# Reordering an eight-core transformer kernel: scores between selections, residual and side products moved, one gate and up tile multiplied by token halves

## What was changed

Four groups of edits:

- Attention a: three of the four selection products come before the first scores and the fourth after them, in bank 7. ScalarE copies the fourth stack. VectorE takes both last pairs of turned maxima as soon as its maxima are done, ahead of the work on the gate weights; the last transposes of maxima move ahead of a values product and go to bank 4. Two roundings on ScalarE move behind the exponentials. The transposes of the first attended half move ahead of those of the second.
- First MLP: its residual is no longer multiplied through the identity on TensorE but added by VectorE, which writes the sum `cur2` that ScalarE copied before.
- First gated MLP: its first gate and up tile is computed in two halves of 128 token columns, the first half before the second half of the input is there. A filler product goes.
- Attention b: the key bias product moves from its start to ahead of the gated MLP, and the two value products move behind the scores. VectorE copies both transposed probability blocks. Two filler products come in.

```diff
-            pool.wait_ge(E("y"), 1)
+            pool.wait_ge(E("y"), HALVES)
...
-            wfc_low(2)
             pool.tensor_tensor(xb[:, :, :], x_in[:, :, :], row["bproj"].unsqueeze(1).broadcast_to([P, HALVES, H]),
                                ALU.add).then_inc(E("xb"), 1)
+            wfc_low(2)
             wfc_low(3)
...
             stack(0, 0)
             stack(2, 2)
             round_fc(0)
+            stack(3, 7)
+            maxima(0, 0, 2, 0)
             round_fc(1)
-            maxima(0, 0, 2, 0)
-            round_fc(2)
...
-            exps(4, 5, 6)
-            maxima(5, 4, 2, 1)
-            exps(7)
-            exps(8, 9, 10, 11)
+            exps(4, 5, 6, 7, 8, 9, 10, 11)
+            round_fc(2)
+            round_fc(3)
             act.wait_ge(E("pv"), 3)
             act.activation(att_raw[1][:, 2 * P:], banks[7][:, 2 * P:], ACT.Copy).then_inc(E("raw1b"), 1)
-            round_fc(3)
...
-            def keep(i):
-                act.wait_ge(E(f"hn_{i}"), 3)
-                act.activation(cur2[:, i, :], banks[PROJ[i]][:, 0:H], ACT.Copy).then_inc(E("cur2"), 1)
             split(3, 0, 0)
-            keep(0)
             undo("up", 1)
             split(3, 1, 7)
-            keep(1)
             act.wait_ge(E("mqk"), 1)
             act.activation(mqk, blocks(banks[6][:, :], KT), ACT.Copy, scale=H ** -0.5).then_inc(E("mqk_kept"), 1)
+            act.wait_ge(E("key_bias_made"), 1)
+            act.activation(key_bias[:, :], banks[1][:, 0:H], ACT.Copy, scale=H ** -0.5).then_inc(E("key_bias"), 1)
...
-            act.activation(key_bias[:, :], banks[0][:, H:2 * H], ACT.Copy, scale=H ** -0.5).then_inc(E("key_bias"), 1)
-            act.wait_ge(E("vw"), 1)
-            act.activation(vw[:, 0, :], banks[7][:, 0:H], ACT.Copy).then_inc(E("vw_act"), 1)
...
-            act.wait_ge(E("pt"), 2)
-            act.activation(pb_t[:, :, tokens(1)], blocks(banks[2][:, 0:H], KT), ACT.Copy).then_inc(E("pb_act"), 1)
+            act.wait_ge(E("vw"), 2)
+            act.activation(vw[:, 1, :], banks[1][:, 0:H], ACT.Copy).then_inc(E("vw_act"), 1)
...
-            for i in range(HALVES):
-                selections(i, *(((0, 2), (0, 1)), ((1,), (2,)))[i])
...
-            for i in range(HALVES):
-                ins = dve.tensor_scalar(y[:, i, :], x_in[:, i, :], mv1[:, i, 0:1], rstd1[:, 0, i:i + 1],
-                                        ALU.subtract, ALU.mult)
-            ins.then_inc(E("y"), 1)
+            for i in range(HALVES):
+                selections(i, *(((0, 2), (0, 1)), ((1,), (2,)))[i])
+            def normalised_twice(i):
+                dve.wait_ge(E("rstd0"), 1)
+                dve.tensor_scalar(y[:, i, :], x_in[:, i, :], mv1[:, i, 0:1], rstd1[:, 0, i:i + 1],
+                                  ALU.subtract, ALU.mult).then_inc(E("y"), 1)
...
+            normalised_twice(0)
             query_low(0)
+            normalised_twice(1)
             query_low(1)
-            stack(1, 1)
-            stack(3, 5)
+            dve.wait_ge(E("selq"), 2)
+            dve.tensor_copy(qst[0:STACK, 2:4, :], blocks(banks[1][0:STACK, :], 2)).then_inc(E("qst_odd"), 1)
...
             dve.wait_ge(E("attention_clear"), 1)
-            maxima(0)
-            maxima(1)
+            for s in range(4):
+                maxima(s)
             dve.wait_ge(E("vp"), 1)
             dve.tensor_copy(vaug[:, :, 0:HD], blocks(banks[7][:, 0:2 * HD], HALVES)).then_inc(E("v"), 1)
-            for s in range(2, 12):
+            for s in range(4, 12):
                 maxima(s)
+            turned_maxima(5, 4, 5)
+            turned_maxima(6, 6, 4)
+            dve.wait_ge(E("pv"), 1)
+            dve.tensor_copy(att_raw[0][:, :], banks[7][:, :]).then_inc(E("raw0"), 1)
...
             lifted("gate", 0)
-            turned_maxima(6, 6)
-            dve.wait_ge(E("pv"), 1)
-            dve.tensor_copy(att_raw[0][:, :], banks[7][:, :]).then_inc(E("raw0"), 1)
...
+            lifted("gate", 1)
...
-            for name, c in (("gate", 1), ("up", 0), ("up", 1), ("down", 0)):
+            lift_on("gate", 1)
+            for name, c in (("up", 0), ("up", 1), ("down", 0)):
                 lifted(name, c)
...
+            def first_mlp_sum(i):
+                dve.wait_ge(E("proj"), i + 1)
+                dve.wait_ge(E("base2"), 1)
+                dve.tensor_tensor(cur2[:, i, :], banks[PROJ[i]][:, 0:H], base2[:, i, :], ALU.add).then_inc(E("cur2"), 1)
+                dve.wait_ge(E("cur2"), i + 1)
+                stats(3, i, cur2[:, i, :])
+            first_mlp_sum(0)
             lifted("down", 1)
-            norm(3, 0, proj_out[0])
+            norm(3, 0, cur2[:, 0, :])
             lift_on("down", 1)
-            dve.wait_ge(E("proj"), 2)
-            stats(3, 1, proj_out[1])
-            norm(3, 1, proj_out[1])
+            first_mlp_sum(1)
             split_low(3, 0)
+            norm(3, 1, cur2[:, 1, :])
             split_second(3, 7, 5)
...
+            def key_bias_sum(i):
+                dve.wait_ge(E("key_bias"), 1)
+                dve.wait_ge(E(f"hn_{i}"), 4)
+                dve.scalar_tensor_tensor(out=products[:, i, :], in0=hn[:, i, :], scalar=1.0, in1=key_bias[:, :],
+                                         op0=ALU.mult, op1=ALU.mult, accum_out=of_token[:, i:i + 1])\
+                    .then_inc(E("of_token"), 1)
+            key_bias_sum(0)
             norm(4, 1, cur3[:, 1, :])
             dve.wait_ge(E("T_1"), 4)
...
+            key_bias_sum(1)
+            dve.wait_ge(E("shift"), 1)
             dve.wait_ge(E("of_token"), HALVES)
             dve.tensor_scalar(constant[:, :], of_token[:, :], shift[:, KT:], None, ALU.add).then_inc(E("constant"), 1)
...
+            dve.wait_ge(E("vw"), 1)
+            dve.tensor_copy(vw[:, 0, :], banks[7][:, 0:H]).then_inc(E("vw_dve"), 1)
+            for i in range(HALVES):
+                dve.wait_ge(E("pt"), i + 1)
+                dve.tensor_copy(pb_t[:, :, tokens(i)], blocks(banks[(4, 2)[i]][:, 0:H], KT)).then_inc(E("pb_t"), 1)
...
-                    pe.wait_ge(E(("qst_even", "qst_odd")[s % 2]), s // 2 + 1)
+                    pe.wait_ge(E(("qst_even", "qst_odd", "qst_even", "qst_even")[s]), (1, 1, 2, 3)[s])
...
-            for r, b in enumerate((0, 1, 2, 5)):
-                select(r, b)
+            for r in range(3):
+                select(r, r)
             pe.wait_ge(E("masks"), 1)
             pe.wait_ge(E("kst"), 1)
-            pe.wait_ge(E("v_t"), 1)
             scores(0)
+            select(3, 7)
             scores(1)
             scores(2)
+            pe.wait_ge(E("max"), 1)
+            turn_maxima(0, 0, 2)
+            scores(3)
+            pe.wait_ge(E("v_t"), 1)
             for j in range(HALVES):
                 ins = pe.transpose(banks[7][:, HD * j:HD * j + HD], v_t[VT, tokens(j)], ident[VT, VT])
             ins.then_inc(E("vp"), 1)
-            pe.wait_ge(E("qst_odd"), 2)
-            pe.wait_ge(E("max"), 1)
-            turn_maxima(0, 0, 2)
-            scores(3)
             pe.wait_ge(E("max"), 2)
...
+            pe.wait_ge(E("max"), 12)
+            turn_maxima(1, 6, 2, b=4)
...
-            pe.wait_ge(E("m_act"), 6)
+            pe.wait_ge(E("m_dve"), 1)
             pe.wait_ge(E("exp"), 6)
             shifted(8)
-            pe.wait_ge(E("max"), 12)
-            turn_maxima(1, 6, 2)
             pe.wait_ge(E("exp"), 7)
             shifted(9, masked=True)
-            pe.wait_ge(E("m_dve"), 1)
+            pe.wait_ge(E("m_dve"), 2)
...
+            pe.wait_ge(E("attn"), 1)
+            turn(5, attn[:, 0, :]).then_inc(E("ts0"), 1)
...
-            pe.wait_ge(E("attn"), 1)
-            turn(5, attn[:, 0, :]).then_inc(E("ts0"), 1)
...
             for c in range(3):
                 project(0, c)
-            pe.wait_ge(E("base2"), 1)
-            residual(PROJ[0], base2, 0, False)
             project(0, 3).then_inc(E("proj"), 1)
             for c in range(3):
                 project(1, c)
-            residual(PROJ[1], base2, 1, False)
             pe.wait_ge(E("hn_0"), 3)
             turn(0, hn[:, 0, :]).then_inc(E("T_0"), 1)
             project(1, 3).then_inc(E("proj"), 1)
             for t in range(KT):
                 ins = accumulate([(banks[6][:, H * t:H * t + H], wqk[:, k, tile(t)], wqk[:, KT + k, :]) for k in range(KT)])
             ins.then_inc(E("mqk"), 1)
+            def key_bias_product(k):
+                return pe.matmul(banks[1][:, 0:H], b[:, KT + k:KT + k + 1].broadcast_to([P, P]), wqk[:, k, :],
+                                 start=(k == 0), stop=(k == 1))
+            pe.wait_ge(E("cur2"), 1)
+            key_bias_product(0)
             pe.wait_ge(E("hn_1"), 3)
             turn_apart(7, 5, hn[:, 1, :]).then_inc(E("T_1"), 1)
-            warm(4, 1)
+            key_bias_product(1).then_inc(E("key_bias_made"), 1)
+            for name in ("gate", "up"):
+                pe.wait_ge(E(name), 2)
+            pe.wait_ge(E("hi_0"), 1)
+            pe.wait_ge(E("lo_0"), 2)
```

(103 more changed lines are left out.)

## The computation

```python
x = x + attn_a(layernorm(x))   # 16 heads of 16, one shared k and v head, causal;
                               # holds its own layernorms, residuals and a gelu MLP 256 -> 1024 -> 256
x = x + ffn(layernorm(x))      # down(silu(gate(x)) * up(x)), 256 -> 768 -> 256, weights rounded to 8 bits
x = x + attn_b(layernorm(x))   # one head over 256 features, no mask, softmax, output product
x = x + ffn(layernorm(x))      # the same gated MLP again
```

## Baseline

| | before |
|---|---|
| time, median of 2 runs | 94.26 us (94.19 to 94.33) |
| profiled execution's own time | 93.88 us |
| its span (slowest core, 7) | 92.1 us; cores 89.9 to 92.1 |
| PE busy | 84.0 us (91%) |
| DVE, ACT, POOL busy | 61.7, 54.1, 30.1 us |
| chain that ended last | PE 77%, DVE 10%, DMA 4%, ACT 3% |

### One profiled run, no edit

The page is one execution under the profiler, slowest core; times in us unless marked ns, Lnnn a source line. Parts: engine busy times, 40 slices in busy tenths (PEclk is TensorE's granted clock), DMA queues, the critical chain, the costliest instruction groups (busy, mean ns, idle before and its releaser), DMA issues.

```text
span 92.1 us, 1578 instructions; the slowest of 8 cores (89.9 to 92.1 us)
## 1 busy us (share of the span) xinstructions
PE 84.0 (91%) x573; PEld 66.7 (72%) x573; DVE 61.7 (67%) x161; ACT 54.1 (59%) x114; POOL 30.1 (33%) x49
## 2 busy tenths in 40 slices
PE   5949999999999998999999889999999897699960
PEld 1314678778878786998887669998898573499940
DVE  5368248999665477999996639849616747757670
ACT  6305298689983819987998567681433470276400
POOL 5841002837398540755551530002250005000000
PEclk9999999999999999999988999999999999999999
DMA  1479999999895000028987060000000000000003
GB/s 47 88 124 228 312 228 234 327 388 314 214 305 186 17 0 0 0 64 203 225 195 175 0 171 0 0 0 0 0 0 7 0 0 0 4 0 0 0 0 114
DMA packets 6007, 9.60 MB, mean 104 GB/s; under 512 B 752, under 2 KB 4080, under 8 KB 6000
## 3 DMA queue, kind: packets, MB, share of 16 engines
q1 hardware_dynamic: 5136, 7.15, 27.0%
q0 software_dynamic: 864, 2.36, 10.4%
HBM read 6.88 MB, written 0.26 MB: 78 GB/s over the span
## 4 chain that ended last, share of the span: by engine, by line
PE 77%; DVE 10%; DMA 4%; ACT 3%; issue 2%; POOL 1%; SPq 0%
PE bank L776 43%; DMA x_in<-in_x 4%; PE bank L858 4%; PE bank L787 3%; PE bank L869 3%; PE bank L1086 3%; PE bank L850 2%; PE bank L963 2%; PE bank L845 2%; PE bank L843 2%; PE bank L960 2%; PE bank L1113 2%; PE bank L1105 2%; PE bank L1154 2%; DVE bnst L626 1%
## 5 line engine op out<-in xcount | busy, mean ns | idle before, releaser
L234 POOL TENSOR_TENSOR rstd<-mv,neg_half 128x1 f32<-128x1 f32 x8 | 4.6, 575 | 25.0 <-DVE mv L628 25.0
L702 DVE SCALAR_TENSOR_TENSOR probs<-bank,columns,probs 128x256 f32<-128x256 f32 x12 | 5.8, 482 | 5.2 <-ACT probs L456 5.0
L782 PE MATMUL bank<-zeros_b 128*128 128x512 bf16 x21 | 8.3, 523 | 1.1 <-DVE zeros_b L492 1.1
L456 ACT ACTIVATE probs<-bank,columns 128x256 f32<-128x256 f32 x12 | 5.7, 475 | 5.1 <-PE bank L776 4.9
L243 POOL TENSOR_TENSOR wfc_lo<-wfc_raw,wfc_hi 128x512 fp32r<-128x512 f32 x4 | 5.1, 1280 | 8.9 <-ACT wfc_hi L339 8.9
L776 PE MATMUL bank<-wproj_raw,probs 128*128 128x256 f32 x32 | 8.0, 400 | 0.0
L564 DVE TENSOR_REDUCE m<-bank 128x2 f32<-128x512 f32 (+1 forms) x12 | 7.5, 677 | 0.2
L349 ACT ACTIVATE probs<-bank 128x512 f32<-128x512 f32 x12 | 6.7, 597 | 0.4 <-PE bank L858 0.2
L776 PEld LDWEIGHTS bank<-wproj_raw,probs 128*128 128x128 f32 x32 | 6.2, 200 | 0.8
L776 PE MATMUL bank<-in_hi,gate_8bit 128*128 128x256 f32 x24 | 4.9, 286 | 0.9 <-DVE in_hi L669 0.9
L858 PE MATMUL bank<-mid_lo,kst 128*128 128x256 f32 x24 | 5.5, 321 | 0.1
(11 more groups left out here) (225 smaller groups left out, 236.7 us busy)
## 6 DMA issues: line engine op xcount, KB each, us to landing
wfc_raw<-in_wfc SPq DMA_DIRECT2D x1, 1024.0 KB, 8.1
wproj_raw<-in_wproj SPq DMA_DIRECT2D x1, 1024.0 KB, 19.6
gate_raw<-in_gate_w SPq DMA_DIRECT2D x1, 768.0 KB, 13.5
up_raw<-in_up_w SPq DMA_DIRECT2D x1, 768.0 KB, 15.0
down_raw<-in_down_w SPq DMA_DIRECT2D x1, 768.0 KB, 20.8
gate_raw<-gate_lift POOLq DMA_DIRECT2D x2, 384.0 KB, 3.5
up_raw<-up_lift POOLq DMA_DIRECT2D x2, 384.0 KB, 4.2
down_raw<-down_lift POOLq DMA_DIRECT2D x2, 384.0 KB, 3.5
```

Source lines behind the costliest of these rows:

```text
L234: pool.tensor_tensor(dst, src, neg_half[:, 0:dst.shape[1]], ALU.pow).then_inc(E(ok), 1)
L456: act.activation(silu[:, t, :], banks[pairs[t % 3][0]][:, 0:S], ACT.Silu, scale=col["gate_scale"][:, t:t + 1]).then_inc(E("silu"), 1)
L702: dve.scalar_tensor_tensor(out=full[:, t, :], in0=banks[pairs[t % 3][1]][:, 0:S], scalar=col["up_scale"][:, t:t + 1], in1=silu[:, t, :], o ...
L782: pe.matmul(banks[b][:, :], zeros_b[:, :], zeros_b[:, :].unsqueeze(1).broadcast_to([P, 4, P]), start=True, stop=True)
```

## Timing with the edit

Slower: a run takes 4.9% more time than it did.

The changed kernel takes 98.98 us (median of 11 runs, 98.27 to 100.25) against 94.30 us before (median of 10 runs). The ratio is 1.049, with a 95% interval of 1.045 to 1.053: slower by 4.7 us, outside the range given.

A forecast was written before the change was run, and what follows sets the result against it. TensorE was taken to bound nearly every touched stage (77% of the chain). Gains of 0.5 - 0.2 + 0.9 = 1.2 us against 0.4 to 2.4 us lost gave 93.5 to 95.5 us; forecast 94.2 us, range 92.9 to 95.8 us.

The forecast's parts named there:

- the chain's wait for the last turned maxima: Attention a: the chain leaves PE once, for VectorE writing these maxima; the new order removes that, about 0.5 us gained.
- its other moves: Attention a: the early first scores only permute a full stretch of TensorE, so 0.
- The residual: First MLP: identity products of 0.43 + 0.52 us go, a VectorE add of some 0.43 us joins both normalisation chains; 0.2 us lost.
- its 0.86 us: Attention b: key bias product between last transposes and g products; moved into an earlier wait, part of 0.9 us gained.
- The halved tile: First gated MLP: 8 products of 256 columns become 16 of 128, costing some 0.4 us or 2.4 us.
- the lower figure: First gated MLP: at the floor price, 16 products cost at least 1.4 us against 0.94, net some 0.4 us lost.
- The floor: First gated MLP: lowest price of a 128-column product, from one-column products coming 0.09 us apart.
- the float32 rate: First gated MLP: 128-column products at 0.22 us each, 2.4 us lost; slower by over 2% had chance 0.09.

## Afterwards

### Why the prediction was wrong

The kernel became slower by 4.7 us (98.98 against 94.30 us, ratio 1.049), where no change beyond 2% and 92.9 to 95.8 us were forecast.

**Main cause.** The change puts VectorE operations on SBUF data onto the critical path while GpSimd works on SBUF. There they take two to four times as long, and TensorE waits for them. That these two places make the kernel slow is shown by putting each back; that GpSimd is what makes the operation long is shown by experiment for the first, and read from the traces for the second:

- The first MLP's sum is now written to SBUF, and the normalisation of the second half reads it there. It took 1.72 us beside a GpSimd transfer issue and sum; before, it read PSUM beside the same GpSimd work and took 0.54 us. Holding only that GpSimd work back, with nothing removed, brought it to 0.41 us and the kernel from 99.02 to 96.25 us. (That work is a transfer issue and a sum; which of them matters was not separated.) With the residual put back on TensorE the kernel took 95.68 us.
- In attention a, VectorE prepares the second half of the gate weights between the first half's output and the copy of the second half's values. It took 0.94 + 1.30 us beside GpSimd's tensor operations, and TensorE waited 2.14 us. With that piece alone moved back the kernel took 97.16 us, and attention a 21.84 instead of 24.13 us. In the profile before, such a pair of operations took 0.55 + 0.36 us on the up weights.

With both put back the kernel took 95.71 us, against 98.98 us changed and 94.30 us before, and a core at full clock spanned 89.6 us against 89.9 us before.

A second profile of the changed kernel ties the waits to lost clock. On 4 of 8 cores TensorE, after 1.4 us of waiting for the long normalisation, ran at 1.2 GHz for some 3.5 us, and the MLP behind it took 11.6 instead of 10.04 us. With GpSimd held back no core did. Why the same wait lowers the clock of some cores only stays open: in the four other profiles with that wait (1.0 to 1.4 us), one core of 8 or none fell there.

The Trainium skill states the lock in "SBUF — State Buffer", section "Who interferes with whom": VectorE in a two-port mode and GpSimd exclude each other for a whole instruction, and `tensor_scalar` can enter such a mode. The trace agrees in that the long normalisation ended at 56.24 us, 0.17 us behind GpSimd's sum (55.05 + 1.02 = 56.07); as it takes 0.41 us alone, the rows don't show it waiting for the whole of that sum. The Trainium skill states in "TensorE: Matmul & The Clock Gate", section "What's actually happening", that recent activity sets the gated clock. The half-clock stretches behind the gaps agree.

**Point by point.**

- Attention a was forecast to gain 0.5 us, the chain's wait for the last turned maxima, and its other moves were counted as 0. Two steps failed. First, the 0.5 us was no idle time of TensorE. In the profile before (core 7) TensorE went on with other products during VectorE's 0.44 us. It stood idle for some 0.2 us (an estimate: 25.85 - 25.41 = 0.44 us from one row to the next, of which the mask product takes 0.22, as from 26.43 to 26.65):

```profile
25.08 0.48 PE L858 MATMUL bank<-mid_lo,kst 128*128 128x256 f32 x2
25.41 0.39 PE L861 MATMUL bank<-maskt_b,ident_b 128*128 128x512 bf16 x1
25.85 0.74 PE L858 MATMUL bank<-mid_lo,kst 128*128 128x256 f32 x4
26.43 0.39 PE L861 MATMUL bank<-maskt_b,ident_b 128*128 128x512 bf16 x1
26.65 0.60 PE L949 MATMUL bank<-ident,att_raw 128*128 128x128 f32 x4
```

  With the gate work put back, attention a took 21.84 us at full clock, against 21.70 before: nothing was gained. Second, the preparation of the gate weights was not priced in its new place, though before it stood where VectorE had slack. On cores at full clock attention a grew by 2.4 us, of which 1.05 us came back later because VectorE had less to do in the first MLP.
- The residual was forecast to lose 0.2 us. The stretch from the first down-projection to the first gate product grew by 0.38 us, which looks close, but for another reason. The step that failed is the price of the normalisation, taken over from its PSUM form. With GpSimd out of its way the stretch was 0.9 us shorter than before (10.89 against 11.81), part of that from the gate work done earlier and part (0.5 us) from the halved tile.
- Attention b was forecast to gain 0.9 us because the key bias product leaves the place between the last transposes and the g products. It gained 0.67 + 0.12 - 0.22 = 0.57 us at full clock, but for another reason. From those transposes to the g products it took 65.10 to 66.22 us before (core 1) and 67.86 to 68.88 after (core 6), 0.1 us less: TensorE now waits there for its copied input, a wait that the product had covered. The step that failed is that its 0.86 us counted as freed.

```profile
67.86 0.44 PE L794 MATMUL bank<-ident,hn 128*128 128x128 f32 x2
68.88 1.97 PE L778 MATMUL bank<-in_full,wfc_raw 128*128 128x256 f32 x8 [0.59 <-DVE in_full L734]
```

  The rest of the 0.67 us is the first value product, which no longer stands ahead of those transposes: with it put back, the g products came 0.56 us later. Of the 0.22 us, 0.14 went by the same edit; six instructions of value products stand ahead of the first probability transpose where four stood before.
- The halved tile was forecast to cost 0.4 us or 2.4 us. It cost 0.95 us in its stage and saved 0.5 us ahead of it, so the lower figure came out nearly right, by luck: the price of a product and the wait that the first half fills both came out higher than forecast. A product of 128 columns took (58.34 - 56.41) / 16 = 0.12 us, as long as one of 256, as these rows of the second profile show (PE timeline, core 3). The floor had been set at 0.09 us, from one-column products, and the float32 rate, 0.22 us each, which the prediction named as the strongest way to a slower kernel, was not seen.

```profile
56.41 0.53 PE L778 MATMUL bank<-in_hi,gate_8bit 128*128 128x128 f32 x2
56.78 0.38 PE L778 MATMUL bank<-in_lo,gate_8bit 128*128 128x128 f32 x2
...
58.12 0.39 PE L778 MATMUL bank<-in_lo,up_8bit 128*128 128x128 f32 x2
58.34 0.45 PE L778 MATMUL bank<-in_hi,gate_8bit 128*128 128x256 f32 x2
58.63 0.40 PE L778 MATMUL bank<-in_lo,gate_8bit 128*128 128x256 f32 x2
```

- The clock was left out of the sum. In the profile before, no core was granted half clock ahead of its last product, though cores 4 to 7 stood at 0.81 of full speed for 4 to 7 us; after, a single such stretch added some 1.6 us to a core.

Left open: the last gated MLP, whose code didn't change, took 0.37 us longer in every variant with the residual on VectorE and not in the two with it on TensorE. In the former each core's chain shows one VectorE operation of that MLP starting 0.4 us late for nothing that the profile shows, as in these rows of the first profile of the changed kernel:

```profile
92.58 0.41 issue
92.99 0.49 DVE probs L697
```

And 4, 2, 1 or 0 of 8 cores fell to half clock in attention b from kernel to kernel; no experiment isolated that.

### What to carry to other kernels

Before an operation of VectorE is moved, or its input goes from PSUM to SBUF, look at what GpSimd does at that time: its price is not the one it had elsewhere. If the two must meet, let the operation on the critical path go first; here one wait on GpSimd was worth 2.8 us. A wait in the chain is not idle time of TensorE: look at what TensorE did meanwhile, and at what a product was covering before it is moved. And a new TensorE gap of 1.4 to 2 us should be priced at more than its length, as the slowest of eight cores often pays for the clock too.

### What the runs showed of the hardware

- In this tile, where each product has its own weights, an fp32r product of 128 columns took as long as one of 256, 0.12 us: halving the columns doubled the cost of the tile.
- A `tensor_scalar` of 128x256 float32 took 0.41 us from SBUF with GpSimd idle, 0.54 us from PSUM, and 1.72 us from SBUF beside a GpSimd transfer issue and sum.
- On some cores of the changed kernel and its variants TensorE paused inside the values products for nothing that the profile shows, each time after the 59th of 64 instructions; the pauses lasted 0.3 to 2.5 us. Before, all 64 ran together on all 8 cores. Core 0 of the second profile of the changed kernel:

```profile
27.32 1.93 PE L871 MATMUL bank<-probs,vaug 128*32 128x128 f32 x59
31.80 0.42 PE L871 MATMUL bank<-probs,vaug 128*32 128x128 f32 x5 [2.54 <-issue]
```
